# Summing graph edges in 196 fixed chunks into a copy of x in device memory, and transposing h on VectorE

### What does this kernel compute?

```python
x  = float32 (50000, 512)            # node features
src, dst = int32 (25000,)            # edges, sorted by dst; dst = 50000 * u**2, so low nodes have the most edges
agg = segment_sum(x[src], dst, 50000)
h   = x + agg
r   = relu(h @ W1 + b1)              # W1, W2: float32 (512, 512)
y   = x + r @ W2 + b2
out = (y - mean(y)) / sqrt(var(y) + 1e-5)   # over the 512 features
```

### Which lines change?

The edges are cut into 196 chunks of 128 in their order, whatever tile they belong to. For each chunk the rows x[src] are gathered, split into a high and a low part, and multiplied by a one-hot matrix that sums the edges of equal `dst`. ScalarE copies the 128 sums to SBUF, and an indirect DMA adds them to `h_all`, a copy of x in device memory. That copy is made by DMAs of 512 rows on the SyncE queue, ten ahead and then two in a step. Two chunks are worked per step and group (four in the first step). Once the sums that reach a group are added, its h is read back in pieces of 32 rows by 128 features (512 bytes a row). VectorE transposes it in 32x32 blocks (`turn`), and the split into `ht_hi` and `ht_lo` is done from SBUF in two instructions per group. TensorE's transposes and VectorE's addition of x to `agg` are gone, and so is the branch for tiles with many edges; a branch over the whole list stands in for edge lists that are out of order or that reach too far, and `h_base` then chooses a second copy. The residual is taken from x rows that b2 is added to in place, and layer 2 has four PSUM banks instead of two.

The core of the diff, without the preparation of the edge list and the branch for lists that do not fit:

```diff
+            return chunk[0], chunk[1] + k
+        def chunk_exists(chunk):
+            return not isinstance(chunk[0], int) or chunk[1] < n_chunks
+        def nbr_visits(chunk):
+            return chunk[0] + chunk[1] // n_nbr + 1
+        def column(chunk):
+            return bass.ds(n_chunks - 1 - chunk_no(chunk), 1)
+        def chunk_in(step, i):
+            if is_first(step):
+                return 0, lead_chunks + i
+            if i < 2 and (looped(step) or 1 <= step[1] <= last_chunk_step):
+                return step[0], 2 * step[1] + 6 + i
+            return None
+        def chunk_split_in(step, i):
+            if is_first(step):
+                return 0, 6 + i
+            if i >= 2 and (looped(step) or 1 <= step[1] < last_chunk_step):
+                return step[0], 2 * step[1] + 6 + i
+            return None
...
+        def over_steps(eng, body):
+            for c in range(first_looped):
                 body((0, c))
+            with eng.Fori(0, copy_pairs) as m:
                 body((m, first_looped))
                 body((m, first_looped + 1))
+            with eng.Fori(0, chunk_pairs) as m:
+                body((m, after_copies))
+                body((m, after_copies + 1))
+            for c in range(after_chunks, last + 2):
                 body((0, c))
...
+        def ht_view(mem, b, j0):
+            half = gw // 2
+            return mem[:, :, b * half + j0 * Q:(b + 1) * half].rearrange("p k (j b) -> p j k b", b=Q)
+        def ht_src(b, j0):
+            return ht_f[b][:, j0:gw // Q // 2, :].rearrange("p j (k b) -> p j k b", b=Q)
+        def copies_in(step):
+            return step[1] < after_copies and (looped(step) or step[1] <= last_copy_step)
...
+            def copy_block(j, parity, rows):
+                sp.dma_start(h_all[rows, :], x[rows, :]).then_inc(copied[parity], 16)
+            def block_rows(j):
+                return bass.ds(n_nodes - top_rows - gw * j, gw)
...
+            def load_x(group):
+                a, skip = group[1] % 2, skipped(group)
+                sp.dma_start(x_mem[a][:, skip // P:TPG, :],
+                             x[bass.ds(group_row(group) + skip, gw - skip), :].rearrange("(t p) d -> p t d", p=P)
+                             ).then_inc(x_in[a], 16)
+            def load_h(group):
+                a, skip = group[1] % 2, skipped(group)
+                wait_apart(sp, (added, 16 * 2 * (number(group) + 1)), (turned, 2 * number(group) - 2))
+                for c in range(kb_n):
+                    rows = h_all[bass.ds(h_base + (group_row(group) + skip), gw - skip), P * c:P * (c + 1)]
+                    sp.dma_start(h_blk[a][Q * c:Q * (c + 1), skip // Q:gw // Q, :],
+                                 rows.rearrange("(j b) d -> b j d", b=Q)).then_inc(h_in[a], 16)
+            load_x((0, 0))
...
+            def step_loads(step):
+                if copies_in(step):
+                    for parity in range(2):
+                        j = 2 * number(step) + lead_blocks + parity
+                        wait_apart(sp, (copied[parity], 16 * (number(step) + lead_blocks // 2)))
+                        copy_block(j, parity, block_rows(j))
+                if not is_first(step) and step[1] != 1 and group_exists(step):
+                    wait_apart(sp, (y_done, count((plus(step, -2), TPG - 1))))
+                    load_x(step)
+                ahead = plus(step, 2)
+                if group_exists(ahead):
+                    load_h(ahead)
+            over_steps(sp, step_loads)
...
+            def gather(chunk):
+                slot = chunk[1] % n_nbr
+                wait_apart(pool, (nbr_hi_done, chunk_no(later(chunk, 1 - n_nbr))),
+                           (nbr_lo_done, chunk_no(later(chunk, 1 - n_nbr))))
+                nc.gpsimd.tensor_copy(src_now[slot][:], src_col[:, column(chunk)]).then_inc(src_now_done, 1)
+                wait_apart(pool, (src_now_done, chunk_no(later(chunk, 1))))
+                pool.indirect_dma_start(nbr[slot][:], None, x,
+                                        bass.IndirectOffsetOnAxis(ap=src_now[slot][:], axis=0)
+                                        ).then_inc(nbr_in[slot], 16)
+            def add_sums(chunk):
+                wait_apart(pool, (added, 16 * chunk_no(chunk)))
+                nc.gpsimd.tensor_copy(put_now[:], put_col[:, column(chunk)]).then_inc(put_now_done, 1)
+                wait_apart(pool, (put_now_done, chunk_no(later(chunk, 1))), (sums_done, chunk_no(later(chunk, 1))))
+                pool.indirect_dma_start(h_all, bass.IndirectOffsetOnAxis(ap=put_now[:], axis=0),
+                                        sums[chunk[1] % 2][:], None, compute_op=ALU.add).then_inc(added, 16)
+            pool.wait_ge(src_known, 1)
+            for k in range(n_nbr):
+                gather((0, k))
...
+            def wait_for_copies(chunk):
+                blocks = later(chunk, 3)
+                wait_apart(pool, (copied[0], 16 * (2 * blocks[0] + (blocks[1] + 1) // 2)),
+                           (copied[1], 16 * (2 * blocks[0] + blocks[1] // 2)))
+            for k in range(lead_chunks):
+                wait_for_copies((0, k))
+                add_sums((0, k))
+                gather((0, k + n_nbr))
+            def step_edges(step):
                 for i in range(TPG):
+                    chunk = chunk_in(step, i)
+                    if chunk is None:
+                        continue
+                    if copies_in(step):
+                        wait_for_copies(chunk)
+                    add_sums(chunk)
+                    if chunk_exists(later(chunk, n_nbr)):
+                        gather(later(chunk, n_nbr))
+            over_steps(pool, step_edges)
...
+            def split_nbr_hi(chunk):
+                slot = chunk[1] % n_nbr
+                act.wait_ge(nbr_in[slot], 16 * nbr_visits(chunk))
+                wait(act, agg_done, chunk_no(later(chunk, -1)))
+                nc.scalar.copy(nbr_hi[slot % 2][:], nbr[slot][:]).then_inc(nbr_hi_done, 1)
+            def take_sums(chunk):
+                slot = chunk[1] % 2
+                act.wait_ge(agg_done, chunk_no(later(chunk, 1)))
+                wait(act, added, 16 * chunk_no(later(chunk, -1)))
+                nc.scalar.copy(sums[slot][:], agg_ps[slot][:]).then_inc(sums_done, 1)
+            def split_ht_hi(group, b):
+                a, j0 = group[1] % 2, skipped(group) // Q if b == 0 else 0
+                act.wait_ge(turned, 2 * number(group) + b + 1)
+                wait(act, l1_done, blocks_to(plus(group, -2), TPG - 1))
+                nc.scalar.copy(ht_view(ht_hi[a], b, j0), ht_src(b, j0)).then_inc(ht_hi_done, 1)
...
+            def step_act(step):
+                a, skip = step[1] % 2, skipped(step)
                 for i in range(TPG):
+                    if group_exists(step):
+                        act.wait_ge(l1_done, blocks_to(step, i))
+                        wait(act, r_lo_done, blocks_to(step, i) - 2)
+                        nc.scalar.activation(relu_f[i % 2][:, skip:gw], l1_ps[i % 2][:, skip:gw], ACT.Relu,
                                              bias=b1_col[:, i:i + 1]).then_inc(relu_done, 1)
+                    if chunk_in(step, i) is not None:
+                        take_sums(chunk_in(step, i))
+                    if group_exists(step):
+                        act.wait_ge(relu_done, blocks_to(step, i))
+                        wait(act, l2_done, count((plus(step, -2), TPG - 1)))
+                        nc.scalar.copy(r_hi[a][:, i, skip:gw], relu_f[i % 2][:, skip:gw]).then_inc(r_hi_done, 1)
+                    if i < 2 and group_exists(plus(step, 1)):
+                        split_ht_hi(plus(step, 1), i)
+                    if chunk_split_in(step, i) is not None:
+                        split_nbr_hi(chunk_split_in(step, i))
+                    tile = tile_of(plus(step, -1), i - 2)
                     if exists(tile):
...
+            def split_nbr_lo(chunk):
+                slot = chunk[1] % n_nbr
+                dve.compute_val(n_chunks - 1 - chunk_no(chunk))
+                wait_apart(dve, (agg_done, chunk_no(later(chunk, -1))))
+                V.tensor_scalar(onehot[slot % 2][:], iota_f[:], run_col[:, column(chunk)], None, ALU.is_equal
+                                ).then_inc(onehot_done, 1)
+                dve.wait_ge(nbr_hi_done, chunk_no(later(chunk, 1)))
+                V.tensor_tensor(nbr_lo[slot % 2][:], nbr[slot][:], nbr_hi[slot % 2][:].bitcast(F32), ALU.subtract
+                                ).then_inc(nbr_lo_done, 1)
+            def turn(group, b):
+                a, j0 = group[1] % 2, skipped(group) // Q if b == 0 else 0
+                half = gw // Q // 2
+                dve.wait_ge(h_in[a], 64 * visits(group))
+                wait(dve, ht_lo_done, 2 * number(group) + b - 1)
+                V.transpose(ht_f[b][:, j0:half, :].rearrange("p j n -> p (j n)"),
```

(200 more changed lines are left out.)

722 lines of the change are left out of this document (224 added, 498 removed).

### What did one profiled run look like?

The page is one execution under the profiler, slowest core; times in us unless marked ns, Lnnn a source line. Parts: engine busy times, 40 slices in busy tenths (PEclk is TensorE's granted clock), DMA queues, the critical chain, the costliest instruction groups (busy, mean ns, idle before and its releaser), DMA issues.

```text
span 2655.9 us, 59092 instructions
## 1 busy us (share of the span) xinstructions
PE 2563.9 (97%) x11613; PEld 2038.2 (77%) x11614; DVE 2396.1 (90%) x4362; ACT 1511.0 (57%) x2748; POOL 1189.5 (45%) x1468
## 2 busy tenths in 40 slices
PE   1999999999999999999999999999999999999979
PEld 1787787787788878888878888887777787877747
DVE  4899999999999999999999999999999899999736
ACT  2556556566565656656565665655555555555424
POOL 4434444444443443443444344344555555555550
PEclk9999999999999999999999999999999999999989
DMA  3334443434443444433434344344444444444331
GB/s 110 96 125 128 124 129 120 128 124 125 128 122 123 128 129 124 124 128 121 128 123 129 121 128 127 121 131 129 133 139 137 143 140 137 143 140 138 118 112 60
DMA packets 223972, 332.76 MB, mean 125 GB/s; under 512 B 92454, under 2 KB 92954, under 8 KB 223482
## 3 DMA queue, kind: packets, MB, share of 16 engines
q0 software_dynamic: 36864, 120.39, 14.9%
q1 hardware_dynamic: 128306, 103.46, 14.4%
q10 hardware_dynamic: 58312, 104.79, 11.1%
HBM read 225.89 MB, written 102.60 MB: 124 GB/s over the span
## 4 chain that ended last, share of the span: by engine, by line
DVE 50%; PE 32%; issue 12%; DVEq 2%; ACT 1%; POOL 1%; DMA 0%; SPq 0%; ACTq 0%; POOLq 0%
PE bank L865 15%; PE bank L878 13%; DVE hi_lo L704 8%; DVE xb_mem L735 8%; DVE bn_parts L762 7%; DVE y_mem L759 7%; DVE onehot L696 6%; DVE ht_lo L740 6%; DVE r_lo L747 5%; PE bank L852 2%; PE bank L811 1%; DVE rstd L770 1%; PE bank L844 1%; DVEq L242 1%; DVE mean_var L764 1%
## 5 line engine op out<-in xcount | busy, mean ns | idle before, releaser
L417 POOL DMA_INDIRECT nbr<-in_x_dram,edges_in x392 | 416.1, 1062 | 1032.3 <-issue 747.6
L522 ACT ACTIVATE relu_f<-bank,b_col 128x512 f32<-128x512 f32 x392 | 269.7, 688 | 818.3 <-PE bank L865 814.7
L878 PE MATMUL bank<-w_hi,r_hi 128*128 128x512 f32 x1568 | 651.2, 415 | 0.0
L427 POOL TENSOR_TENSOR lo_hi<-nbr,hi_lo 64x512 fp32r<-64x512 f32 x392 | 513.7, 1310 | 291.8 <-ACT lo_hi L502 285.5
L865 PE MATMUL bank<-ht_hi,w_hi 128*128 128x512 f32 x1568 | 629.9, 402 | 2.5 <-DVE ht_lo L740 0.8
L865 PE MATMUL bank<-ht_lo,w_hi 128*128 128x512 f32 x1568 | 621.6, 396 | 0.0
L865 PE MATMUL bank<-ht_hi,w_lo 128*128 128x512 f32 x1568 | 621.1, 396 | 0.0
L878 PE MATMUL bank<-w_hi,r_lo 128*128 128x512 f32 x1568 | 619.7, 395 | 0.0
L878 PE MATMUL bank<-w_lo,r_hi 128*128 128x512 f32 x1568 | 618.7, 395 | 0.0
L865 PEld LDWEIGHTS bank<-ht_hi,w_hi 128*128 128x128 f32 x1568 | 296.3, 189 | 94.3 <-DVE ht_lo L740 17.9
L704 DVE TENSOR_TENSOR hi_lo<-nbr,lo_hi 64x512 fp32r<-64x512 f32 x392 | 344.8, 880 | 17.2 <-ACT lo_hi L502 5.0
(11 more groups left out here) (98 smaller groups left out, 2949.3 us busy)
## 6 DMA issues: line engine op xcount, KB each, us to landing
x_rows<-in_x_dram SPq DMA_DIRECT2D x388, 256.0 KB, 2.7
out_dram<-o_mem ACTq DMA_DIRECT2D x388, 256.0 KB
edges_in<-edge_pairs SPq DMA_DIRECT2D x780, 0.5 KB, 2.0
nbr<-in_x_dram,edges_in POOLq DMA_INDIRECT x392, 3.7
w_stage<-in_L_gnn_W_dram ACTq DMA_DIRECT2D x2, 1024.0 KB, 5.5
w_stage<-in_x_dram,more_src POOLq DMA_INDIRECT x64, 3.5
x_rows<-in_x_dram SPq DMA_DIRECT2D x4, 168.0 KB
out_dram<-o_mem ACTq DMA_DIRECT2D x4, 168.0 KB
```

Source lines behind the costliest of these rows:

```text
L417: pool.indirect_dma_start(nbr[i][:], None, x, bass.IndirectOffsetOnAxis(ap=edges_in[i][:, 0:1], axis=0)).then_inc(nbr_in[i], 16)
L427: nc.gpsimd.tensor_tensor(lo_hi[i % 2][0:half_p, :], nbr[i][0:half_p, :], hi_lo[i % 2][0:half_p, :].bitcast(F32), ALU.subtract).then_inc(l ...
L522: nc.scalar.activation(relu_f[i % 2][:, 0:n], l1_ps[i % 2][:, 0:n], ACT.Relu, bias=b1_col[:, i:i + 1]).then_inc(relu_done, 1)
L878: ins = nc.tensor.matmul(l2_ps[i % 2][:], r[:, k, i * P:(i + 1) * P], w[:, k, :], start=(t == 0 and k == 0), stop=(t == 2 and k == kb_n - 1))
```

### What were the times without the change?

| | |
|---|---|
| device time, median of 3 runs | 2658.53 us (2654.93 to 2658.97) |
| the profiled execution | 2657.54 us, span 2655.9 us |
| TensorE matmul (PE) busy | 2563.9 us, 97% |
| VectorE (DVE) busy | 2396.1 us, 90% |
| ScalarE (ACT) busy | 1511.0 us, 57% |
| GpSimd (POOL) busy | 1189.5 us, 45% |
| granted TensorE clock, mean | 0.992 |
| DMA | 332.76 MB, mean 125 GB/s |
| chain that ended last | VectorE 50%, TensorE 32%, issue 12% |

### What was predicted before the run?

The prediction took TensorE as the bound, with VectorE just behind. It summed 2268 us for 391 tiles, 80 us of start and drain and 35 us of small waits to about 2385 us, range 2330 to 2500 us.

### What happened to the run time?

Change in run time: -10.9%.

The changed kernel takes 2367.62 us (2365.62 to 2370.01), against 2657.07 us before, a ratio of 0.8911 with a 95% interval of 0.8896 to 0.8927. That is 289.5 us less.

A forecast was written before the change was run, and what follows sets the result against it.

The forecast's parts named there:

- TensorE as the bound: Steady work after the change: 24 matmuls and one one-hot matmul per tile, 5.80 us, 2268 us over 391 tiles.
- The price of the transposes: Per tile before: four transposes with the change of operands cost TensorE some 0.44 us, 0.67 us less one matmul.
- VectorE just behind: Middle stretch of 600 us before: VectorE busy 570.91 us, against 599.39 us for TensorE, the bound.
- VectorE's load after: Per group after the change: VectorE takes 20 to 22 us, under TensorE's 23.2 us.
- The estimate for the new transposition: VectorE's two transposes of 128x1024 per group: about one element per lane and cycle, 1.1 to 1.4 us.
- The account of the time before: Middle stretch before: 2758 matmuls at about 29 per tile, so a tile takes about 6.31 us.
- Start and drain: Both ends of the kernel: start before steady work as long as before, about 60 us; drain some 20 us.
- Small waits: Across the changed kernel: 1 to 2% of small waits, entered in the sum as 35 us.
- The danger named, DMA: First 44 steps: share near 0.9; if engines fill, h late, steps about 30 us, time near 2690 us.

### Why was the prediction right, and which of its steps were off?

**The main cause, as measured.** The kernel went from 2657.07 to 2367.62 us because TensorE's own stream of instructions became shorter, and because VectorE was unloaded at the same time, from 24.3 to 18.6 us busy per group of four tiles, so that it could follow. Four transposes a tile, put back into the changed kernel without anyone waiting for them, cost 167.5 us (2535.08 us). The further steps for tiles with more than 128 edges, left out of the kernel before, gave 81.6 us (2572.57 us beside 2654.16). Some 40 of the 289.5 us remain. Two counts account for most of them: before, a tile had 1.34 one-hot matmuls (2758 matmuls over 94 tiles, less 28), after it one, which is 0.34 x 0.232 us x 391 = 31 us; and layer 1 now starts at 60.3 us instead of 66.9. These terms were measured in different kernels, so their sum is a consistency check and not a proof of each.

**TensorE as the bound, at one matmul per 0.232 us: right.** The prediction priced a tile after the change at 25 matmuls, 5.80 us; it measured 5.83 us, with TensorE busy 600.00 of 600 us at a granted clock of 1.00. The price of the transposes, 0.44 us a tile read from the gap between two matmuls, was confirmed at 0.43 us.

**"VectorE just behind": right, but closer and for another reason than was said.** With the transposes alone taken out of the kernel before, the time fell by only 46 us (2607.8 us), since VectorE then held it at 6.25 us a tile. With VectorE's statistics alone cut short it fell by 15.6 us, to 6.32 us a tile. The kernel before took 6.38 us, so both bounds lay within 0.13 us of it, and neither relief gives much without the other. With the transposes, most of the statistics and the tiles' further steps all out, the kernel still took 2470.9 us, and VectorE led the chain with 71%. Only when the subtraction on GpSimd that makes the low part of the first 64 gathered rows of a tile (64x512) was cut to 16 columns as well did it reach 2382.9 us. VectorE was held by instructions that stretched while GpSimd subtracted: the addition of b2 to the x rows took 0.90 us on average with that subtraction and 0.69 without, the one-hot 0.89 and 0.34. This is shown for that kernel; how much of the changed kernel's gain is due to GpSimd's subtraction alone was not run.

**VectorE's load after, 20 to 22 us per group: too high.** It measured 18.6 us (477.69 us over 25.75 groups). The step that failed was to carry the mean durations of the kernel before over to the change. These means held the stretching by GpSimd's subtraction, which the change drops. The one-hot went from 0.843 to 0.281 us, of which 0.06 us go with its new form (without the subtraction the old form took 0.34), the split of 128 rows from 0.880 to 0.683 us, and the addition of b2, which the prediction left as it was, from 0.793 to 0.667 us. With two, two and four of them in a group that is 2.0 us, and 18.6 + 2.0 us lies in the predicted range. The estimate for the new transposition, 1.1 to 1.4 us, was right: 1.238 us.

**The account of the time before: incomplete.** The prediction took 6.31 us a tile before, from 29 matmuls each; it was 6.38. 392 tiles at 6.31 us and 80 us of start and drain are 2554 us, some 104 us short of the measured time. The pace explains some 28 us of that; most of the rest was in the tiles with more than 128 edges at the low nodes, which stall TensorE and which the prediction never named as a saving (81.6 us). The total came out all the same, because it was built up from the matmuls that remain and not by taking savings off the old time.

**Start and drain of 60 and 20 us: right in size, the start by luck.** The prediction gave no reason why the start should be as long as before. Layer 1 began at 60.3 us (66.9 us before the change), but after other work: two indirect DMAs that add sums to `h_all` took 10.3 and 9.1 us one behind the other, and VectorE began to transpose the h that was read back after them at 55.9 us. The drain, from the last matmul of layer 1 at 2343.7 us to the end, was 20 us.

**Small waits of 35 us: too large.** From its first matmul of layer 1 to its last of layer 2 TensorE stood idle some 12 us, all before 120 us. What the span of 2363.9 us holds beyond 60 us of start and 391 x 5.83 us is some 24 us, and 20 of them are the drain that the prediction had already counted. This term, less the 0.03 us a tile by which the pace was set too low, is the main reason why the forecast of 2385 us was 17 us too long.

**The danger named, DMA: its load was right, its effect did not come.** The prediction saw a DMA share near 0.9 while x is being copied; it was 0.95 between 120 and 600 us. TensorE was busy all 480 us of that stretch. VectorE waited only twice in the whole run for h to arrive, 17.7 us together, both times in the first 100 us. One piece of h lands 7.6 us after its issue (median), and in the middle of the run it is issued some 23 us before VectorE transposes it. After the start, a nearly full DMA share did not delay this kernel.

### What carries over to other kernels?

When two engines are each busy 95% of the time or more, price both before taking work off one: here removing the transposes alone was worth 46 us, and putting them back cost 167.5 us once VectorE had room. Before a mean duration is carried over to a changed kernel, compare it with the fastest instance of the same instruction. A mean far above it (here 0.84 us beside 0.34) can be contention, which another engine's instruction owns and which goes when that one goes. And check that a price per tile times the number of tiles gives the time before: what is left over (here 104 us) is a stage that has not been read yet.

### What did the runs show of the hardware?

A VectorE instruction with both operands in SBUF can take three times its length when GpSimd subtracts SBUF tiles beside it: with the transposes, most of the statistics and the further steps left out of the kernel before, a 128x512 addition took 2.24 us beside a subtraction of 1.30 us, and 0.69 us alone. In the kernel before, all 392 instances of three instructions of VectorE, namely the addition of b2 to the x rows, the one-hot, and the addition of x to the sums in PSUM (duration ns, minimum/median/maximum, first and last start):

```profile
L735 DVE TENSOR_TENSOR xb_mem<-x_rows,b_rows x392: 657/693/1895, 70.1 to 2635.1; 128x512 f32<-128x512 f32 x196
```

```profile
L696 DVE TENSOR_SCALAR onehot<-iota_f,base_of,edges_in x392: 335/808/2161, 44.3 to 2605.0; 128x128 fp32r<-128x128 f32 x196
```

```profile
L721 DVE TENSOR_TENSOR h_rows<-bank,x_rows x392: 678/681/694, 52.4 to 2610.9; 128x512 f32<-128x512 f32 x196
```

The addition of two SBUF tiles and the one-hot spread widely, and the addition that takes one operand from PSUM never does, although from 800 to 1400 us at least 50 of its 94 instances ran beside a subtraction. A stretched addition ends at a fixed distance behind the subtraction, as if it waited it out: in the same 600 us, each of the 12 stretched additions of b2 ended 0.55 to 0.57 us after the subtraction beside it. Not every meeting stretches VectorE: 12 times another subtraction of VectorE with both operands in SBUF (`r_lo`) began 0.24 to 0.36 us before GpSimd's and kept its 0.68 us, and then GpSimd's took 1.46 to 1.58 us instead of 1.28 to 1.31.

The Trainium skill, page "SBUF — State Buffer", section "Who interferes with whom", states that a VectorE instruction with two SBUF inputs contends with a GpSimd instruction that reads SBUF, and that one with at most one SBUF input, outside the two-port modes, does not. The traces agree for the two additions: 0.69 us became up to 1.9 us, and 0.681 us stayed within 0.694. The same section of the Trainium skill says that `tensor_scalar` can enter a two-port mode and contend, which fits the one-hot, but no run here shows which mode it was in.
